# Accumulating the expert FFN's output over four experts at a time instead of two

## The edit

The quarters become halves of four experts. All four experts of a half are loaded, cast and summed ahead of the first W1 matmul of that half; the stream of the second half is emitted after the W2 matmuls of the first. `wa` still holds four experts: each now has one slot for W1 and W2 together, while before W1 had four slots and W2 four slots in two alternating pairs. A W2 chunk accumulates 32 matmuls instead of 16, and `xr` gets 64 additions in each call instead of 128.

```diff
-        def stream_q(q):
-            for el in range(2):
-                e_ = 2 * q + el
+        for half in range(2):
+            exps = list(range(half * 4, half * 4 + 4))
+            for e_ in exps:
                 slot = e_ % 4
-                w1c = slot * 2048
+                w1c = slot * 4096
+                w2c = slot * 4096 + 2048
...
-                w2c = 8192 + (q % 2) * 4096 + el * 2048
...
-                        reads=[sl_stg[1]], writes=[sl_wffn2[(q % 2) * 2 + el]])
...
+                        reads=[sl_stg[1]], writes=[sl_wffn2[slot]])
+            for e_ in exps:
                 slot = e_ % 4
-                row0 = (q % 2) * 4 + el * 2
+                row0 = slot * 2
...
-        def y_q(q):
             for dch in range(NC):
...
-                def mm_y(e, dch=dch, yb=yb, q=q):
-                    for el in range(2):
+                def mm_y(e, dch=dch, yb=yb, half=half):
+                    for slot in range(4):
...
-                rd = ([sl_wffn2[(q % 2) * 2 + el] for el in range(2)]
-                      + [sl_gh[(q % 2) * 4 + g_] for g_ in range(4)])
+                rd = [sl_wffn2[s2] for s2 in range(4)] + [sl_gh[g] for g in range(8)]
...
-        stream_q(0)
-        for q in range(4):
-            if q < 3:
-                stream_q(q + 1)
-            stage_q(q)
-            y_q(q)
```

More of the change, by code:

```diff
@@ L407, in stream_q @@
                                     reads=[sl_ps[pbb], sl_cols], writes=[sl_b1])
-                w2c = 8192 + (q % 2) * 4096 + el * 2048
[L409 to L415, removed]
-                        reads=[sl_stg[1]], writes=[sl_wffn2[(q % 2) * 2 + el]])
-        def stage_q(q):
-            for el in range(2):
-                e_ = 2 * q + el
-                slot = e_ % 4
-                w1c = slot * 2048
                 for hh in range(2):
@@ L438, in stage_q @@
                         reads=[sl_ps[pbb]], writes=[sl_cs1[slot * 2 + hh]])
-            for el in range(2):
-                e_ = 2 * q + el
+                for hh in range(2):
+                    sch.emit("g", lambda e, e2=e_, hh=hh: e.dma_start(
+                        bass.AP(stg, 1024, [[2048, 128], [1, D]]),
+                        bass.AP(f_w2, (e2 * EH + hh * 128) * D, [[D, 128], [1, D]])),
+                        writes=[sl_stg[1]], inc=16)
+                    sch.emit("s", lambda e, wcol=w2c + hh * 1024: e.activation(
+                        wa[:, wcol:wcol + 1024], stg[:, 1024:2048], AF.Copy),
+                        reads=[sl_stg[1]], writes=[sl_wffn2[slot]])
+            for e_ in exps:
                 slot = e_ % 4
-                row0 = (q % 2) * 4 + el * 2
+                row0 = slot * 2
                 for nt in range(NTT):
@@ L449, in stage_q, with mm_s1 @@
                 for hh in range(2):
-                    def mm_s1(e, e2=e_, hh=hh, w1c=slot * 2048):
+                    def mm_s1(e, e2=e_, hh=hh, w1c=slot * 4096):
                         for ci in range(8):
@@ L479, in stage_q @@
                             writes=[sl_gh[row0 + hh]])
-        def y_q(q):
             for dch in range(NC):
                 yb = [0, 1, 2, 3] if dch % 2 == 0 else [4, 5, 6, 7]
-                def mm_y(e, dch=dch, yb=yb, q=q):
-                    for el in range(2):
+                def mm_y(e, dch=dch, yb=yb, half=half):
+                    for slot in range(4):
                         for hh in range(2):
[L488 to L491, removed]
+                            wcol = slot * 4096 + 2048 + hh * 1024 + dch * 128
+                            grow = (slot * 2 + hh) * T
+                            last1 = (slot == 3 and hh == 1 and half == 0)
                             for nt in range(NTT):
@@ L495, in mm_y @@
                                     ghb[:, grow + nt * TT: grow + nt * TT + TT],
-                                    start=(el == 0 and hh == 0), stop=last1)
-                    if q == 3:
+                                    start=(slot == 0 and hh == 0), stop=last1)
+                    if half == 1:
                         for nt in range(NTT):
```

## The computation

```python
x = x + 0.5 * ffn(layernorm(x)); x = x + attn(layernorm(x)); x = x + 0.5 * ffn(layernorm(x))

def _L0_ffn_ref(x, Wg, ln_scale, ln_bias, W1, b1, W2, b2):   # E = 8 experts, D = 1024, H = 256
    top1 = jnp.argmax(xt @ Wg.T, axis=-1)
    ...
    def body(y, p):
        h = jax.nn.gelu((xhat * s_e + b_e) @ w1 + bb1, approximate=False)
        out = h @ w2 + bb2
        mask = (top1 == eid)[:, None].astype(out.dtype)
        return (y + mask * out, None)
```

## Where the time went without the edit

| what | us |
|---|---|
| time, 2 runs | 4859.83 and 5004.27, median 4932.05 |
| the profiled execution, time | 4855.16 |
| its span, slowest core | 4853.6 (the eight: 4838.4 to 4853.6) |
| TensorE matmul busy | 3415.4 (70%) |
| VectorE, ScalarE busy | 1720.1 (35%), 1058.5 (22%) |
| mean granted TensorE clock | 0.815 |
| last W2 matmul of a quarter to first W1 matmul of the next, first call | 34.6, 35.4, 9.4 |
| the same, second call | 8.5, 8.5, 8.5 |
| one staged W1 tile to the next in the first call's opening stream (206.47 to 259.49, six) | 8.84 |
| first 16 matmuls of a W2 stretch (from 2412.86), the next 16 | 5.83, 3.63 |

### One profiled run, no edit

One profiled execution on the slowest core, in us unless ns is written; L12 is line 12 of the kernel. 1 busy time (PEld: TensorE's weight loads), 2 busy tenths in 40 slices (PEclk: granted clock), 3 DMA queues, 4 the chain that ended last, 5 costly groups with the idle time before them and its releaser, 6 DMA issues.

```text
span 4853.6 us, 39867 instructions; the slowest of 8 cores (4838.4 to 4853.6 us)
## 1 busy us (share of the span) xinstructions
PE 3415.4 (70%) x13560; PEld 1381.1 (28%) x13560; DVE 1720.1 (35%) x2670; ACT 1058.5 (22%) x1680; POOL 155.7 (3%) x244
## 2 busy tenths in 40 slices
PE   3477775456999996368844578653689999943777
PEld 0233321122444441123311233220234444411332
DVE  2222235552433334222323233456423333431333
ACT  1211112233222221222111221131422222112210
POOL 0000000110000000000000000010100000000000
PEclk7677787687999997678876788785889999966888
DMA  2111001022212210110030210020221221102101
GB/s 80 39 35 35 31 1 51 19 65 75 86 53 91 66 53 0 48 57 26 9 139 13 65 57 5 0 65 13 70 95 53 87 70 62 43 0 69 35 27 70
DMA packets 60565, 237.71 MB, mean 49 GB/s; under 512 B 6848, under 2 KB 7104, under 8 KB 56272
## 3 DMA queue, kind: packets, MB, share of 16 engines
q1 hardware_dynamic: 30416, 117.71, 7.5%
q0 software_dynamic: 29952, 117.45, 7.5%
HBM read 218.36 MB, written 16.78 MB: 48 GB/s over the span
## 4 chain that ended last, share of the span: by engine, by line
PE 64%; DVE 13%; ACT 8%; DMA 8%; issue 6%; DVEq 0%; ACTq 0%; SPq 0%; POOLq 0%; POOL 0%
PE ps L775 17%; PE ps L454 10%; PE ps L808 10%; PE ps L493 9%; DMA stg<-f_w 5%; PE ps L650 5%; PE ps L256 3%; DVE ghb L475 2%; ACT wa L382 2%; ACT htmp L470 2%; DVE xmm L302 2%; PE ps L530 1%; DMA stg<-a_w 1%; PE ps L314 1%; PE ps L458 1%
## 5 line engine op out<-in xcount | busy, mean ns | idle before, releaser
L775 PE MATMUL ps<-xmm,wa 128*128 128x512 bf16 x4096 | 896.3, 382 | 43.6 <-ACT htmp L788 32.4
L454 PE MATMUL ps<-xmm,wa 128*128 128x512 bf16 x2048 | 567.9, 446 | 201.2 <-ACT htmp L470 201.2
L775 PEld LDWEIGHTS ps<-xmm,wa 128*128 128x128 bf16 x4096 | 402.6, 98 | 537.2 <-issue 60.1
L493 PE MATMUL ps<-ghb,wa 128*128 128x512 bf16 x2048 | 483.9, 399 | 66.8 <-DVE ghb L475 66.8
L808 PE MATMUL ps<-ghb,wa 128*128 128x512 bf16 x2048 | 463.8, 390 | 53.4 <-DVE ghb L795 53.4
L475 DVE TENSOR_TENSOR ghb<-htmp,ps 128x512 bf16<-128x512 bf16 x256 | 175.9, 687 | 825.1 <-ACT htmp L470 805.1
L795 DVE TENSOR_TENSOR ghb<-htmp,ps 128x512 bf16<-128x512 bf16 x256 | 175.9, 687 | 756.0 <-PE ps L775 684.0
L510 DVE SCALAR_TENSOR_TENSOR xr<-ps,xr 128x512 f32<-128x512 f32 x512 | 317.8, 683 | 238.8 <-PE ps L493 153.5
L818 DVE TENSOR_TENSOR xr<-xr,ps 128x512 f32<-128x512 f32 x512 | 317.4, 682 | 190.1 <-PE ps L808 190.1
L454 PEld LDWEIGHTS ps<-xmm,wa 128*128 128x128 bf16 x2048 | 223.7, 112 | 550.1 <-issue 390.2
L470 ACT ACTIVATE htmp<-ps,bias 128x512 bf16<-128x512 f32 x256 | 154.8, 688 | 749.2 <-PE ps L458 749.2
(11 more groups left out here) (114 smaller groups left out, 2122.0 us busy)
## 6 DMA issues: line engine op xcount, KB each, us to landing
stg<-a_w SPq DMA_DIRECT2D x96, 512.0 KB, 3.6
stg<-a_w POOLq DMA_DIRECT2D x96, 512.0 KB, 4.6
stg<-f_w SPq DMA_DIRECT2D x64, 512.0 KB, 3.5
stg<-f_w POOLq DMA_DIRECT2D x64, 512.0 KB, 3.9
stg<-a_wg SPq DMA_DIRECT2D x32, 512.0 KB, 3.3
stg<-a_wc POOLq DMA_DIRECT2D x32, 512.0 KB, 4.3
xr<-xin POOLq DMA_DIRECT2D x8, 1024.0 KB, 17.4
xr<-xin SPq DMA_DIRECT2D x8, 1024.0 KB, 13.0
```

Of the source, the lines that this page charges most:

```text
L454: e.matmul(ps[nt][:, 0:TT], wa[:, wcol:wcol + 128], xmm[:, xcol(ci, nt * TT): xcol(ci, nt * TT) + TT], start=(ci == 0), stop=False)
L493: mm = e.matmul(ps[yb[nt]][:, 0:TT], wa[:, wcol:wcol + 128], ghb[:, grow + nt * TT: grow + nt * TT + TT], start=(el == 0 and hh == 0), sto ...
L775: mm = e.matmul(ps[pbs[nt]][:, 0:TT], wa[:, wofs + ci * 128: wofs + ci * 128 + 128], xmm[:, xcol(ci, nt * TT): xcol(ci, nt * TT) + TT], st ...
```

## Expected

TensorE was taken to bound the kernel, stopping in ffn where weights stream or Gelu must finish. Three later calls at +54 us in all and the first at -28 us gave +26 us on 4855, so 4882 us, range 4845 to 4930.

## On the chip

The kernel now needs 0.98% more time.

The changed kernel is slower by 1%: ratio 1.0098, 95% interval 1.0083 to 1.0112. Its profiled execution took 4906.34 us against 4855.16 us before, 51 us more; the spans are 4904.7 and 4853.6 us. Some executions of either kernel ran with the cores of a die at a lower clock and are left out of every ratio; they lift the plain medians (4905.27 us after, 4956.65 us before in this set), which therefore can't be set against each other.

A forecast was written before the change was run, and what follows sets the result against it.

The forecast's parts named there:

- The middle stop: Between the halves of each later call: TensorE idle 56 us, 50 for casting three experts plus 6 for sums and mask.
- three gaps of 8.5 us: TensorE's gaps in each later call of the kernel before, which the prediction took one 56 us idle stretch to replace.
- the first call: First ffn call: gaps of 79.4 us and 12.7 us of waits and restarts become one 67 us gap; start gains 3: -28 us.
- the strongest other way: W1 and W2 tiles overlap less; six remaining experts' loads cost 5 us more each in four calls: 4980 us; slower by over 2%: 0.07.
- The start of a call: Opening of each later call: the second W1 group would start near 2093 instead of 2084.8, +8 us.
- the later ones: The three later ffn calls: +18 us a call, +54 us in all.
- start and Gelu waits: In each later call: start +8 us; 8 us of longer Gelu waits go (8.00 against the usual 2.83, and one of 5.66).
- the W2 stretches: W2 matmuls of each later call: two slow restarts of 2.2 us go.
- The additions: VectorE's halved additions to `xr`: off the path, so halving them brings nothing.

## Looking back

### Why the prediction held at 2%, and missed half of the loss

**The main cause of the outcome.** With the W2 product accumulated over four experts, every chunk of it reads all four W2 slots, so none is free until the last of the 256 matmuls is done. ScalarE works in order: it waits 49.53 us with expert 4's W2 and casts the weights of experts 5 to 7 only then, while TensorE stands. The stop behind the W2 matmuls was three times 8.5 us in a later call before and is one of 53.7 to 55.0 us now: 76.8 us in the three later calls became 163.4 us, +86.6 us, more than the whole loss of 51 us. Gains elsewhere take back a part of it, and more stops for masks add to it (below). Three runs show that the held slot, and the casts queued behind it, cause this stop. With the W2 matmuls in two passes of two experts, back to back, the stop was 26 us and the ratio to the kernel before 0.9936. With only expert 4's W2 in a slot of its own and the accumulation over four kept, it was 37.5 us and 0.9996. With the W1 casts of experts 4 to 7 put ahead of the W2 matmuls, and so ahead of the cast that must wait, it was 15 us and 0.9852. The changed kernel's ratio is 1.0098.

**The middle stop.** The prediction had the wait of expert 4's W2 cast for the last W2 matmul, and from it 56 us of idle time in each later call, for three gaps of 8.5 us. Measured: 55.0, 54.7 and 53.7 us. For the first call it said 67 us in place of 79.4 us; measured: 66.7 us. These terms held, and the strongest other way, a stream that takes 5 us more for each expert, did not come: the cycle stayed at 16.8 us.

**The start of a call.** It said that the second W1 group starts 8 us later, as the first one no longer runs under the stream. In the second call it starts 69.2 us after the first column sum, against 61.6 us before: 7.6 us. With the first W1 group of each half put back under its stream in the later calls, the opening and the middle one, the kernel took as long as the one before (ratio 0.9999): the loss can also be won back by filling the stops, with the slot held as long as ever.

**The step that failed: a term was missing.** The prediction replaced "three gaps of 8.5 us" by one stop and left out that two of those gaps do not vanish: between experts 1 and 2 and between 5 and 6, TensorE must still wait for Gelu and for VectorE to release the mask's banks, 4.66 us each time. Such stops were four in a call and are six, 74.7 us before and 112.2 us after in all four calls, +37.5 us. It is in every call: the first gained 20.0 us instead of 28, and the later ones lost 20.5, 21.4 and 27.5 us instead of 18. The other terms together came out some 14 us more favourable (the middle stops 5 us, start and Gelu waits 5 us, the W2 stretches 4 us), so that the sum was +49.4 us and not +26 us. In this the prediction was lucky: with the missing term alone it would have been off by 37.5 us and not by 23 us.

**The number as it was put.** 4882 us stood for "26 us more than the profiled 4855 us". The stated median before was 4932.05 us, the middle of only two runs, 4859.83 and 5004.27 us, and beside it 4882 us reads as a kernel made faster by 1%, while the change made it slower by 1%. The prediction counts from 4855 us but never says that the stated median is no base to compare its time with. The measured 4905 us lies in the range of 4845 to 4930 us, and the ratio, 1.0098, is slower by more than its uncertainty.

**The additions.** The prediction said that halving VectorE's additions brings nothing. With the 64 additions of each call back, in two passes, VectorE worked 1721.8 us instead of 1565.0 us and the kernel took 4826 us instead of 4905 us. That run also frees slots sooner, so its time alone would not show it; but the W2 stretches, in which the additions are made, took 498.7 us in all four calls against 491.5 us, and each half's started some 1.3 us sooner behind the last W1 group. So the 256 additions, 157 us of VectorE's work, cost some 7 us at the most: they are all but off the path.

**The clock.** The mean granted clock fell from 0.815 to 0.808, which could be read as a cause. It is a shadow of the longer stops: 0.50 in the opening stream and 0.54 in the middle stop (the lower level, 1.2 GHz, or near it), 0.98 while W2 matmuls run, and the W1 groups took 629.5 us before and 630.2 us after. The Trainium skill, page "TensorE: Matmul & The Clock Gate", part 1, says that the idle array falls to half its clock and that activity releases it. The trace agrees. Two fewer slow restarts of W2 stretches in each call, 2.2 us each (5.83 - 3.63 us, the first and the next 16 matmuls of a stretch before) and 17.6 us in all, would make most of the 21.2 us that these lost.

### What to carry to other kernels

A longer accumulation saves additions and restarts, but each of its chunks reads every operand slot of the group, so all of them stay taken to its last chunk; look at what the next loads wait for before joining groups. Where an engine casts or copies in order, one cast that must wait holds up all behind it, also those whose slots are free: put the free ones first, as the W1 casts here, whose move ahead of the W2 matmuls, with each W2 load just ahead of its expert's Gelus, was worth 2.4% against the changed kernel (0.9852 against 1.0098). When stages are merged, count the stops that remain inside the merged stage, and not only those that go; the Trainium skill, page "Perfetto Trace Analysis", section "Optimization Strategy", says to find the gaps on the engine in question and to make what releases them start sooner, and the stop of 55 us that fell to 15 us agrees.

### What the runs showed that was not expected

Two runs came out more than 30 us and 70 us below every theory on record (W2 matmuls after each two experts, and in two passes), both for one reason: accumulating by twos frees the first pair's W2 slots a stretch ahead. Run back to back, that is 27.5 us ahead of the end; with the other pair's W1 groups in between, ScalarE did not wait at all. Streaming W1 of four experts beside the W2 matmuls lengthened these by less than 1 us in 57 (57.64 against 56.80 us in one later call, 56.8 us in the other two).
